# The end of a gated-attention and expert kernel: keys and queries of the last two blocks on VectorE, an earlier last send, one store a block

### What is the reference?

```python
x = L0_attn_inputs                                   # (32, 256, 128) f32
xn = _layernorm(x, axis=-1)
s = _L0_attn_ref(xn, Wq, Wk, Wg1, Wg2, Wv, Wg, bg, Wo)
g = _silu(_L0_ffn_ref(xn, router_w, w1, w2))
x = x + s * g

# attention: 16 heads, 4 wide for keys, 8 for values
q, k, v = heads(xn @ Wq), heads(xn @ Wk * SCALE), heads(xn @ Wv)
log_gate = log_sigmoid(heads(xn @ Wg1 @ Wg2)) / 16
state = state * exp(log_gate)[..., None] + k[..., :, None] * v[..., None, :]   # per token
o = einsum('bhd,bhde->bhe', q, state)                                          # per token
o = (o - mu) * rsqrt(var + EPS)
s = silu(xn @ Wg + bg) * o @ Wo
# experts: top 2 of 8 by router logits, softmax weights, w2 after exact GELU of w1
```

### What does the change do?

- `key_decay` and `query_decay` of blocks 14 and 15 are issued by VectorE: for 14 in slot 7 of the last step, for 15 in the middle of the reads of block 14.
- The send of the last tile stands one slot earlier, ahead of GpSimd's product for block 14.
- x of a block is kept by sequence and then half (`x_at`), not by half and then sequence, and a block leaves in one DMA of 256 KB instead of two of 128 KB. The add writes in the new order.
- `OWN` loses block 13, so GpSimd gates 13 blocks and VectorE 3. GpSimd's gating products stand at other places between its other work, one of them ahead of the outer products of block 15.
- `outer` waits for the state of its own buffer, instead of for all four at its first product.

```diff
-    ob = out.rearrange("(n s) (c p) d -> n c p s d", s=2, p=P)
+    ob = out.rearrange("(n s) (c p) d -> n p (s c) d", s=2, p=P)
...
+        def x_at(t):
+            return t - t % TILES + t % 2 * 2 + t % TILES // 2
...
-        OWN = (0, FAR - 1, FAR, FAR + 1)
+        OWN = (0, FAR, FAR + 1)
...
-                    t = TILES * b + 2 * c
-                    sp.dma_start(xs[:, t:t + 2, :], xb[b, c]).then_inc(block_in[b], 16)
+                    half = xs[:, TILES * b:TILES * b + TILES, :].rearrange("p (s c) d -> p c s d", s=2)
+                    sp.dma_start(half[:, c], xb[b, c]).then_inc(block_in[b], 16)
...
                 sp.wait_ge(summed, b + 1)
-                for c in range(2):
-                    t = TILES * b + 2 * c
-                    sp.dma_start(ob[b, c], xs[:, t:t + 2, :]).then_inc(stored, 16)
+                sp.dma_start(ob[b], xs[:, TILES * b:TILES * b + TILES, :]).then_inc(stored, 16)
...
             if i == 0:
                 wait(eng, k_done, b + 1)
-                wait(eng, state_done, 4 * b)
+            wait(eng, state_done, 4 * (b - 1) + i + 1)
...
@@ GpSimd, the steps
-                    u = units(k, e, -5)
-                    if u is not None:
-                        send_back(u)
+                    for u in (units(k, e, -5), units(k, 7, -5) if k == FAR and e == 6 else None):
+                        if u is not None and not (k == FAR and e == 7):
+                            send_back(u)
...
-                    if LENT <= k < blocks and e == 6:
+                    if LENT <= k < FAR and e == 6:
                         key_decay(pool, k)
                         query_decay(pool, k)
+                    if LENT <= k < blocks and e == 6:
                         outer(pool, k, 0)
...
@@ GpSimd, the end
             gate_out(pool, FAR - 1)
-            pool.wait_ge(down_done, SLOTS)
-            key_decay(pool, FAR + 1)
-            query_decay(pool, FAR + 1)
+            gate_back(pool, LEFT[0], gated_pool)
             for i in range(TILES):
                 outer(pool, FAR + 1, i)
-            gate_back(pool, LEFT[0], gated_pool)
+            gate_back(pool, LEFT[1], gated_pool)
             gate_out(pool, FAR)
-            for b in LEFT[1:7]:
+            for b in LEFT[2:8]:
                 gate_back(pool, b, gated_pool)
             gate_out(pool, FAR + 1)
-            for b in LEFT[7:]:
+            for b in LEFT[8:]:
                 gate_back(pool, b, gated_pool)
...
@@ VectorE, add_back
-                dve.tensor_tensor(xs[:, TILES * b:TILES * b + TILES, :], held(b)[:, :].rearrange("p (t d) -> p t d", d=P),
-                                  back[b % len(back)], ALU.add).then_inc(summed, 1)
+                dve.tensor_tensor(xs[:, TILES * b:TILES * b + TILES, :].rearrange("p (s c) d -> p s c d", s=2),
+                                  held(b)[:, :].rearrange("p (s c d) -> p s c d", s=2, c=2),
+                                  back[b % len(back)].rearrange("p (c s) d -> p s c d", s=2), ALU.add).then_inc(summed, 1)
...
@@ VectorE, slot 7 of the last step, and the end
                         gate_silu(k + 1)
+                        key_decay(dve, k)
+                        query_decay(dve, k)
                         log_gate(k + 1)
...
             for i in range(TILES):
+                if i == 2:
+                    dve.wait_ge(down_done, SLOTS)
+                    key_decay(dve, FAR + 1)
+                    query_decay(dve, FAR + 1)
                 read_state(FAR, i, late_state[i % 2])
                 sum_keys(FAR, i)
```

More of the change, by code:

```diff
@@ L292, in _ @@
                     load_back(b + len(back))
-            sp.wait_ge(stored, 16 * 2 * blocks)
+            sp.wait_ge(stored, 16 * blocks)
         def outer(eng, b, i):
@@ L414, in normal @@
                 for t in range(TILES * b, TILES * b + TILES):
-                    i = pool.tensor_scalar(row[:, t, 0:P], xs[:, t, :], rstd[:, t:t + 1], shift[:, t:t + 1], ALU.mult, ALU.add)
+                    i = pool.tensor_scalar(row[:, t, 0:P], xs[:, x_at(t), :], rstd[:, t:t + 1], shift[:, t:t + 1], ALU.mult, ALU.add)
                 i.then_inc(xn_pool, 1)
@@ L486, in normal @@
                     t = TILES * b + j
-                    i = act.activation(row[:, t, 0:P], xs[:, t, :], ACT.Identity, bias=shift[:, t:t + 1], scale=rstd[:, t:t + 1])
+                    i = act.activation(row[:, t, 0:P], xs[:, x_at(t), :], ACT.Identity, bias=shift[:, t:t + 1], scale=rstd[:, t:t + 1])
                 i.then_inc(xn_done, 1)
@@ L713, in stats_of @@
                 for j in range(TILES):
-                    i = dve.bn_stats(stats[:, TILES * b + j, :], xs[:, TILES * b + j, :])
+                    i = dve.bn_stats(stats[:, TILES * b + j, :], xs[:, x_at(TILES * b + j), :])
                 i.then_inc(stats_done, 1)
```

### What does the profiler show before the change?

One profiled execution on the slowest core, in us unless ns is written; L12 is line 12 of the kernel. 1 busy time (PEld: TensorE's weight loads), 2 busy tenths in 40 slices (PEclk: granted clock), 3 DMA queues, 4 the chain that ended last, 5 costly groups with the idle time before them and its releaser, 6 DMA issues.

```text
span 468.2 us, 10949 instructions
## 1 busy us (share of the span) xinstructions
PE 355.1 (76%) x2909; PEld 270.7 (58%) x2909; DVE 344.5 (74%) x808; ACT 275.5 (59%) x608; POOL 307.8 (66%) x339
## 2 busy tenths in 40 slices
PE   0543255655679999999999999999999999885730
PEld 0422132222267778787878786978787878753320
DVE  7986878776767685868685868677777768585784
ACT  1583361455165859494858586766767675843361
POOL 5708787777542675848485757584857666777881
PEclk9999999669989999999999999999999999997975
DMA  5889111133220121211111121212121211012668
GB/s 139 251 243 126 52 37 52 58 111 114 76 63 19 32 58 35 53 37 48 47 45 45 45 53 35 54 36 55 35 56 31 59 35 37 18 36 76 249 167 238
DMA packets 49928, 35.79 MB, mean 76 GB/s; under 512 B 6680, under 2 KB 45344, under 8 KB 49872
## 3 DMA queue, kind: packets, MB, share of 16 engines
q1 hardware_dynamic: 44912, 24.83, 20.6%
q0 software_dynamic: 4960, 10.27, 7.2%
HBM read 16.93 MB, written 18.14 MB: 75 GB/s over the span
## 4 chain that ended last, share of the span: by engine, by line
PE 52%; POOL 7%; issue 6%; ACT 5%; DVE 1%; DMA 1%; POOLq 0%; SPq 0%; ACTq 0%; DVEq 0%
PE y_ps L1244 16%; PE state_ps L1171 9%; PE h_ps L1234 4%; PE h_ps L1236 4%; PE h_ps L1235 4%; ACT L621 3%; PE misc_ps L1270 2%; POOL kv L302 2%; PE misc_ps L1111 2%; PE misc_ps L1109 2%; PE misc_ps L1110 2%; PE turn_ps L1214 2%; PE misc_ps L1207 1%; ACT h_act L566 1%; PE misc_ps L1180 1%
## 5 line engine op out<-in xcount | busy, mean ns | idle before, releaser
L442 POOL DMA_INDIRECT mixed<-silu,slot x91 | 93.4, 1026 | 78.2 <-DVE silu L971 65.3
L1244 PE MATMUL y_ps<-w_sb,h_act 128*128 x728 | 100.3, 281 | 0.2
L1244 PEld LDWEIGHTS y_ps<-w_sb,h_act 128*128 128x128 f32 x728 | 88.6, 192 | 2.4 <-issue 1.1
L422 POOL DMA_INDIRECT slots<-row,place_u x64 | 66.2, 1035 | 30.8 <-issue 19.0
L961 DVE SCALAR_TENSOR_TENSOR mix<-y_ps,slot,ya 128x128 f32<-128x128 f32 x91 | 31.8, 349 | 62.2 <-ACT ya L571 62.1
L1234 PE MATMUL h_ps<-slot_t,w_hi 128*128 128x128 f16 x364 | 67.8, 220 | 9.3 <-ACT h_act L566 9.3
L566 ACT ACTIVATE h_act<-h_ps 128x512 f32<-128x512 f32 x91 | 54.6, 602 | 28.9 <-PE h_ps L1236 27.2
L1171 PE MATMUL state_ps<-kv,tri 128*128 128x512 f32 x120 | 65.5, 628 | 5.9 <-DVE qs L901 4.9
L506 ACT ACTIVATE proj<-misc_ps 128x448 f32<-128x448 f32 x64 | 34.7, 542 | 56.7 <-PE misc_ps L1111 56.7
L1235 PE MATMUL h_ps<-slot_t,w_hi 128*128 128x128 f16 x364 | 67.6, 220 | 0.0
L1236 PE MATMUL h_ps<-slot_t,w_lo 128*128 128x128 f16 x364 | 67.6, 219 | 0.0
(11 more groups left out here) (270 smaller groups left out, 797.4 us busy)
## 6 DMA issues: line engine op xcount, KB each, us to landing
slot<-slots SPq DMA_DIRECT2D x91, 65.5 KB, 1.9
xs<-in_L_attn_inputs_dram SPq DMA_DIRECT2D x32, 128.0 KB, 3.0
out_dram<-xs SPq DMA_DIRECT2D x32, 128.0 KB, 2.3
slots<-pad SPq DMA_DIRECT2D x55, 65.5 KB
back<-mixed SPq DMA_DIRECT2D x7, 256.0 KB, 3.8
mixed<-silu,slot POOLq DMA_INDIRECT x91, 2.3
w_raw<-in_L_ffn_w_dram SPq DMA_DIRECT2D x1, 1024.0 KB, 7.6
w_sb<-in_L_ffn_w_dram SPq DMA_DIRECT2D x2, 512.0 KB, 9.5
```

Source lines behind the costliest of these rows:

```text
L422: pool.indirect_dma_start(slots[:, :], bass.IndirectOffsetOnAxis(place_u[:, t:t + 1], 0), row[:, t, :], None).then_inc(sent[t // TILES], 16)
L442: pool.indirect_dma_start(mixed[:, :], bass.IndirectOffsetOnAxis(slot[u % RING][:, TOKEN:TOKEN + 1].bitcast(U32), 0), silu[u // 2 % SILU][ ...
L1244: m = pe.matmul(y_ps[u % 2][:, i * P:(i + 1) * P], h_act[u % 3][:, (2 * i + f) * P:(2 * i + f + 1) * P], w2_sb[f][:, bass.ds(experts[u][i] ...
```

### How fast was the old version?

| | value |
|---|---|
| median of 3 executions | 470.4 us (470.2 to 472.08) |
| profiled execution, its own time | 470.11 us |
| span of its trace | 468.2 us |
| busy: PE, DVE, ACT, POOL | 76%, 74%, 59%, 66% |
| DMA issues of stores `out_dram<-xs` | 32 of 128.0 KB, 2.3 us to landing |
| DMA issues of loads `back<-mixed` | 256.0 KB each, 3.8 us to landing |

### What was expected?

Bound after the last expert tile by the GpSimd-VectorE hand-over, then the stores: last add 4 us sooner near 459.2, DMA engines full, last landing near 463, end 5 us sooner: 465.2 us, range 462.8 to 468.3.

### Did it help?

The kernel needs nearly the same time, 0.36% less.

The change made the kernel a little faster: 469.64 us median (467.11 to 471.61, 22 runs) against 470.95 us (470.2 to 473.41, 22 runs) measured beside it, a ratio of 0.9964 with a 95% interval of 0.9947 to 0.9981. That is 1.3 us by the medians and 1.7 us by the ratio, where 5 us had been forecast. The profiled execution took 468.05 us with a span of 465.9 us, against 470.11 and 468.2 before.

The account below looks back on a forecast made before the run.

Parts of the forecast that it names:

- the last store's landing: End of the kernel: stores fed from about 447.7 us end near 462, the last landing near 463, end 5 us sooner.
- GpSimd's end: After the last expert tile: GpSimd ends near 455.8 instead of 458.54, last add near 459.2 instead of 463.24 us.
- One gating product more on GpSimd and one fewer on VectorE: Gating after the last expert tile: GpSimd takes 1.16 us more, VectorE loses 0.69 us.
- Keys and queries (the decays) on VectorE: Last two blocks: about 0.35 us each on VectorE, mostly in idle time; GpSimd sheds 4 x 0.72 = 2.9 us.
- the earlier send: Last tile's send, with the decays moved: block 15's outer products about 3.5 us sooner, VectorE's reads some 3 us sooner.
- An issue was priced per store, not per byte: SyncE's store queue, 3 us behind the last add: sixteen issues need 9 us and no longer bind.
- the DMA engines bind at about 292 GB/s: Final stores: 14 blocks of 262 KB need 12.6 us, two loads about 1.5 us more.
- The strongest way to slower: VectorE beside GpSimd: four decays stretched to 1.9 us cost 6 us against 3 gained, near 473 us; slower: 0.05.

### Why was the prediction wrong?

It forecast 465.2 us, 5 us faster and at most 468.3; measured were 469.64 us and a ratio of 0.9964, about 1.5 us faster.

The main cause: after the change the execution ends with GpSimd's closing DRAIN, and the prediction took the last store's landing, forecast near 463 us, for the end. A DRAIN is the record with which each engine closes; the prediction's account had no term for it. SyncE was past its wait for the stores at 463.4 us, against 467.8 before: that forecast held, and by its own terms, as the last 14 stores were issued in 12.33 us where 12.6 had been reckoned. But the execution ended at 465.9 us, because GpSimd closes with a DRAIN that ended 9.15 us after its last product, at 465.7. Before the change GpSimd's DRAIN ended at 467.7 and SyncE, which waits for the stores, was through at 468.0, so the kernel had two limits within 0.3 us and the prediction knew one. The change moved the stores by 4.4 us and GpSimd's last product by 2.0 us, and the smaller counted. This was shown from both sides: with two 1.2 us products added to the end of GpSimd's program, which nothing reads, the closing record grew by 2.37 us and the kernel went back to the time of before (ratio 0.9998); with the single store a block alone on the kernel before, the stores landed 2.1 us sooner and the time did not move (ratio 0.9993, 0.9974 to 1.0012).

The steps one by one:

- GpSimd's end was forecast near 455.8. Its last product ended at 456.55, 0.75 us off. The terms that were named, 2.9 to 3.5 us less work ahead against one product of 1.16 us more, give 456.2 to 456.8 and not 455.8. Part of them failed (below), so it is partly luck that the number came near. The prediction treated this number as a mere supplier of VectorE's last adds; it was the number that mattered.
- One gating product more on GpSimd and one fewer on VectorE was counted as 1.16 us against 0.69, about even. By the trace it is a loss: with block 13 gated by VectorE again the closing record was 1.05 us shorter, still the last to end, and the ratio to before 0.9951 instead of 0.9964. The intervals overlap, so the loss is read from the trace and not shown by the times.
- Keys and queries (the decays) on VectorE were to take 2.9 us off GpSimd, and with the earlier send the reads were to follow 3 us sooner. This step failed too. The decays took 0.42 us each on VectorE, near the 0.35 assumed, but the first read of the last block came 2.0 us sooner (0.4 us of it from before the end stage), and not by the decays: with the whole change but keys and queries back on GpSimd the ratio was 0.9972 (0.9952 to 0.9992) and GpSimd's DRAIN ended 0.1 us later than with the change, counted from one and the same VectorE operation. GpSimd was relieved of work that it had time for: VectorE reads the last block only after it has finished block 14's output, 6.7 us after the last block's first outer product began. Most of the gain in the reads came from the send of the last tile, which had stood between GpSimd's first two outer products of block 14; TensorE waited 0.46 us for the second of them. With this send moved and nothing else the last block's first read came 1.2 us sooner, GpSimd's last product 1.2 us sooner, and the ratio was 0.9970 (0.9953 to 0.9988). In that trace the end moved only 0.5 us by the same count, as the stores, two a block, were then last.
- An issue was priced per store, not per byte. That holds only while the queue is empty: the first single store took 0.39 us to issue, the 14 after it 0.88 us each, 256 KB at 298 GB/s. That they were paced by the transfers is read from this rate, with the DMA engines' busy share at 0.99 to 1.02. The conclusion drawn, that the DMA engines bind at about 292 GB/s, held: the last landing came 3.5 us after the last add instead of 4.6, and from 458 to 462 us the DMA engines moved 286 to 290 GB/s instead of 242 to 259.
- The strongest way to slower, VectorE's decays stretched to 1.9 us beside GpSimd, did not happen. The 1.55 us of block 13's `o_n` (the normalized output) stood unchanged, with both inputs in SBUF and GpSimd's outer products beside it. The next `o_n` took 1.03 us beside a gating product before and 0.69 after, with GpSimd idle, while `qs`, which reads PSUM, took 0.69 us beside the outer products. The Trainium skill ("GPSIMD Engine Reference", section Key points) says that the two engines contend where a VectorE instruction has two SBUF inputs. By that rule, the trace agrees for `o_n`. It does not show it for the decays, also from SBUF: the key decays ran while GpSimd stood idle, the query decays overlapped its first outer product by about 0.25 us, and all took 0.42.

The profile's chain of waits ends at the last instruction that computes, VectorE's last add. It shows neither the last landing nor the end of the DRAIN. The records of the closing line were there before the change and would have shown both.

### What carries over to other kernels?

Find what ends last in the records after the last computing instruction, engine by engine, before pricing a change at the end. Here GpSimd's closing DRAIN and the end of the stores lay 0.3 us apart, and a gain on one alone is lost in waiting for the other: 2.1 us sooner stores alone gave nothing. In this kernel GpSimd's last product would have to be over some 9 us before the rest, so its late work is a candidate for another engine. And when several parts are changed at once, the parts priced highest may not be the ones that count: four products moved off GpSimd gave nothing that could be measured, one send moved brought most of what the reads gained, and by the traces the single store a block kept the stores from staying the limit.

### What did the runs show of the hardware?

- GpSimd's closing DRAIN ended 9.1 to 9.2 us after its last product in seven of the eight kernels, also where two products were added or one taken away. Its record begins while products still stand ahead of it, so it reads 14.7 to 18.1 us long. SyncE's takes 7 ns, VectorE's 0.73 us. The Trainium skill ("VectorE: DVE Perf Modes", section The DRAIN you can't avoid) speaks of DRAINs of about 12 ns on all five engines, which come from the preamble and postamble around a kernel. SyncE's 7 ns is of that size, GpSimd's and VectorE's are not; whether these records, which carry a line of the kernel, are of that kind no run here shows.
- With another drain between the first 64 and the last 91 indirect DMAs of GpSimd the tail was 7.5 us, and the drain between ended 5.3 us after the last send of the first series (one execution). The tail is shorter when a drain lies in between; whether it is the DMAs that count, and by what law, is open.
- With one DMA a block the DMA engines moved 286 to 340 GB/s in two-microsecond windows from 450 to 462 us, with rows of 512 B and at first some loads among them. With two DMAs a block, in the kernel before, the windows from 458 to 466 us show 239 to 259 GB/s at busy shares of 0.83 to 0.92. An issue of 128 KB took SyncE 0.54 us there, which is 243 GB/s, so the issues were the pace by these figures.
- A wait that the profile puts down to TensorE's closing was GpSimd's: TensorE's DRAIN was over at 454.8 us, the wait ended at 465.9, 0.2 us after GpSimd's DRAIN. With two products added the wait grew from 2.3 to 4.6 us, with one taken away it fell to 1.1.
